# Fused cross-attention and low-rank FFN on one core: context transposes in unit 1, the second tile's output product in unit 2

**Trace summary.** The page is one execution under the profiler, slowest core; times in us unless marked ns, Lnnn a source line. Parts: engine busy times, 40 slices in busy tenths (PEclk is TensorE's granted clock), DMA queues, the critical chain, the costliest instruction groups (busy, mean ns, idle before and its releaser), DMA issues.

```text
span 616.6 us, 14596 instructions
## 1 busy us (share of the span) xinstructions
PE 532.1 (86%) x5918; PEld 467.3 (76%) x5918; DVE 421.2 (68%) x1086; ACT 196.4 (32%) x381; POOL 148.3 (24%) x114
## 2 busy tenths in 40 slices
PE   3687789798989899798989898889989898878965
PEld 3687678677978788687977797678978797657855
DVE  3953857758685768578686868477777768686643
ACT  1432344224422343143423442054313342322211
POOL 0504410407040512215040604033040604050010
PEclk9858899889998899998999899898999899997896
DMA  6720002001000200102000200110000000000000
GB/s 207 263 69 1 1 2 70 2 1 69 3 2 36 69 3 2 38 1 70 2 9 28 70 2 1 38 36 35 3 35 1 2 2 1 37 1 1 1 36 34
DMA packets 12637, 19.74 MB, mean 32 GB/s; under 512 B 3540, under 2 KB 3540, under 8 KB 12568
## 3 DMA queue, kind: packets, MB, share of 16 engines
q1 hardware_dynamic: 9928, 13.52, 6.4%
q10 hardware_dynamic: 2640, 5.24, 2.3%
HBM read 14.57 MB, written 4.19 MB: 30 GB/s over the span
## 4 chain that ended last, share of the span: by engine, by line
PE 68%; DVE 14%; issue 9%; ACT 6%; DMA 1%; POOL 0%; DVEq 0%; SPq 0%; ACTq 0%; POOLq 0%
PE fill L1011 37%; PE s_exp L1172 9%; PE o_ps L1111 7%; PE s_exp L1171 3%; PE turn L1158 2%; ACT prob L610 2%; DVE top L906 2%; ACT xn L541 2%; PE turn L1117 2%; PE s_max L1127 1%; PE fill L1086 1%; DVE actT_lo L710 1%; DVE shift L919 1%; DVE qk_masked L745 1%; PE s_exp L1011 1%
## 5 line engine op out<-in xcount | busy, mean ns | idle before, releaser
L610 ACT ACTIVATE prob<-s_exp 128x1024 f32<-128x1024 f32 x64 | 65.7, 1027 | 166.1 <-PE s_exp L1172 165.8
L436 POOL TENSOR_TENSOR k_top<-qk,chan_mask 128x1024 fp32r<-128x1024 f32 x32 | 65.8, 2056 | 210.2 <-ACT qk L519 176.4
L906 DVE TENSOR_REDUCE top<-s_max 128x16 f32<-128x1024 f32 x64 | 78.0, 1220 | 35.3 <-PE s_max L1127 30.5
L1172 PE MATMUL s_exp<-qk_masked 64*128 64x128 f32 x1024 | 94.4, 303 | 0.0
L1172 PEld LDWEIGHTS s_exp<-qk_masked 64*128 64x128 f32 x1024 | 81.1, 193 | 1.1
L1111 PEld LDWEIGHTS o_ps<-v_blk,prob 128*64 128x64 f32 x2048 | 66.1, 140 | 18.2 <-issue 9.6
L1111 PE MATMUL o_ps<-v_blk,prob 128*64 128x18 f32 x2048 | 72.4, 214 | 4.7 <-ACT prob L610 4.6
L475 POOL TENSOR_TENSOR x_y<-x_y,bf_row 128x512 f32<-128x512 f32 x16 | 20.0, 1269 | 212.7 <-DVE x_y L806 212.7
L1171 PE MATMUL s_exp<-shift,pick 64*128 64x128 bf16 x512 | 59.2, 221 | 5.9 <-DVE shift L919 5.8
L519 ACT ACTIVATE qk<-fill,bqk 128x256 f32<-128x256 f32 x64 | 28.6, 473 | 101.1 <-PE fill L1011 101.1
L743 DVE TENSOR_TENSOR qk_masked<-qk,chan_mask 128x1024 f32<-128x1024 f32 x32 | 48.4, 1512 | 11.4 <-ACT qk L519 11.4
(11 more groups left out here) (182 smaller groups left out, 1238.8 us busy)
## 6 DMA issues: line engine op xcount, KB each, us to landing
x_in<-in_x_dram SPq DMA_DIRECT2D x8, 512.0 KB, 3.6
c_in<-in_ctx_dram SPq DMA_DIRECT2D x8, 512.0 KB, 3.8
out_dram<-x_y SPq DMA_DIRECT2D x7, 512.0 KB, 2.8
qk<-in_L_xattn_Wk_dram ACTq DMA_DIRECT2D x1, 1024.0 KB, 5.6
qk_masked<-in_L_xattn_Wq_dram ACTq DMA_DIRECT2D x1, 1024.0 KB, 6.2
v_blk<-in_L_xattn_Wv_dram ACTq DMA_DIRECT2D x1, 1024.0 KB, 9.1
xbo_pair<-in_L_xattn_Wo_dram ACTq DMA_DIRECT2D x1, 1024.0 KB, 11.6
x_y<-in_L_ffn_W_dram ACTq DMA_DIRECT2D x1, 1024.0 KB, 14.1
```

The costliest lines, as they stand in the source:

```text
L436: nc.gpsimd.tensor_tensor(k_top[b % 2][:], k_sb[par][:, :, toks].unsqueeze(2).broadcast_to([P, KC, M, S]), chan_mask[:].unsqueeze(1).unsqu ...
L610: nc.scalar.activation(prob[:].rearrange("p a b c n -> p (a b c n)"), s_exp[:].rearrange("p a b c n -> p (a b c n)"), ACT.Exp, scale=SCALE)\
L906: nc.vector.tensor_reduce(top[:, :, 0:2 * M], s_max[:].rearrange("p r k m s -> p r (k m) s"), AX.X, ALU.max)\
L1172: last = mm(dst, k_chan[b % 2][rows, kb, 2 * mp:2 * mp + 2].rearrange("p m s -> p (m s)"), q_par[b % 2][rows, kb].rearrange("p a s -> p (a ...
```

**Starting point.**

| what | before |
|---|---|
| time, median of 3 runs | 615.74 us |
| the profiled execution's own time | 618.47 us |
| its span in the trace | 616.6 us |
| TensorE busy (matmuls) | 532.1 us, 86% |
| VectorE busy | 421.2 us, 68% |
| ScalarE busy | 196.4 us, 32% |
| GpSimd busy | 148.3 us, 24% |
| chain that ended last: PE, DVE | 68%, 14% |
| mean granted TensorE clock | 0.938 |

**Computes.**

```python
def xattn(q, k, v, Wq, bq, Wk, bk, Wv, bv, interference, amp, Wo, bo):
    def proj(x, W, bias):                       # -> b, head, s, dk, M
        y = (x @ W.T + bias).reshape(b, s, H, dk, M)
        return jnp.transpose(y, (0, 2, 1, 3, 4))
    def interfere(x):
        return x + 0.1 * amp[0] * jnp.einsum('bhsdi,hij->bhsdj', x, interference)
    qh, kh, vh = (interfere(proj(...)) for each of q, k, v)
    scores = jnp.einsum('bhqdm,bhkdm->bhqkm', qh, kh) / math.sqrt(dk)
    weights = jax.nn.softmax(scores, axis=3)
    out = jnp.einsum('bhqkm,bhkdm->bhqdm', weights, vh)
    return merge_heads(out) @ Wo.T + bo

def ffn(h, W, b, A, B, gate_w, gate_b):         # top-1 of four ranks 8, 16, 32, 64
    r = RANKS[argmax(h @ gate_w.T + gate_b)]    # for each token
    return h @ W.T + b + h @ A[:r].T @ B[:, :r].T

x = x + xattn(layernorm(x), ctx, ctx, ...)
x = x + ffn(layernorm(x), ...)
```

**Modification.** The pair `c0`, `c1` moves from the first slot of unit 2 to the second slot of unit 1, and `o1` moves from the second slot of unit 1 to the first slot of unit 2. The tables of the first and of the last group stay. The order of the fills was `o0 v0 v1 o1 c0 c1 k0 k1 ...` and becomes `o0 v0 v1 c0 c1 o1 k0 k1 ...`, so `c0` now takes bank 1, `c1` bank 0, and `o1` bank 1 again. ScalarE and VectorE work through the same table, each at its own place in a unit: VectorE does a first slot ahead of the shift, a second slot behind the output's norm, the layer norm steps and the masks.

```diff
--- before.py
+++ after.py
@@ -68,8 +68,8 @@
     LATE = tuple(f"W{n}{c}" for n in "of" for c in range(KC))
     EARLY = ("O0", "H0")
 
-    SLOTS = ((("o0",), ("v1",), ("c0", "c1"), ("x0", "x1"), ("q1",), ("h0", "h1"), ("k3",), ("f2",)),
-             (("v0",), ("o1",), ("k0", "k1"), ("q0",), ("k2",), ("f0", "f1"), ("xt0", "xt1"), ("f3",)))
+    SLOTS = ((("o0",), ("v1",), ("o1",), ("x0", "x1"), ("q1",), ("h0", "h1"), ("k3",), ("f2",)),
+             (("v0",), ("c0", "c1"), ("k0", "k1"), ("q0",), ("k2",), ("f0", "f1"), ("xt0", "xt1"), ("f3",)))
     ZERO_SLOTS = ((("Wo0", "Wo1"), ("Wo2", "Wo3"), ("x0", "x1"), (), ("c0", "c1"), ("Wf0",), ("Wf1",), ("k3",)),
                   (("v0",), ("v1",), ("q0",), ("q1",), ("k0",), ("k1",), ("k2",), ("Wf2", "Wf3")))
     LAST_SLOTS = (((), (), (), (), ("h0", "h1"), (), ("O0",), ("f3",)),
```

**Outcome.** Change in run time: +3.8%.

| | before (four runs) | changed (four runs) |
|---|---|---|
| median time | 616.17 us | 640.64 us (634.5 to 643.61) |
| ratio to before, 95% interval | | 1.0384 (1.0342 to 1.0425) |
| profiled execution, its span | 618.47 us, 616.6 us | 639.37 us, 637.6 us |
| TensorE, VectorE busy | 532.1, 421.2 us | 543.4, 430.8 us |
| GpSimd busy | 148.3 us | 156.2 us |

The change made the kernel 3.8% slower. The number of instructions is the same (14,596), and yet VectorE and GpSimd are busy for 9.6 and 7.9 us longer.

What follows compares the result with a forecast made beforehand. The prediction took TensorE to bound the kernel. It summed 615.7 us before, 0.6 for the pause coming back at o1 and 2 for the delayed reduction of maxima to 618 us, range 608 to 624.

Steps and rivals of the forecast that it cites:

- the removed pause (k0's wait for the context transposes) comes back at o1: Before o1: a wait of about 1.9 us for c0's PSUM bank replaces k0's pause, adding 6 x about 0.1 us.
- units 1 and 2 take TensorE as long as before: From unit 1's turn of maxima through o1: TensorE reaches k0 at 211.2, against 211.12 before.
- the clock falls during o1 and delays unit 2's shift, and that the masks then push the next reduction: Behind o1's pause: clock drops during o1, unit 2's shift comes over a microsecond later, VectorE's masks push the next reduction.
- the size of this push: At the reduction of maxima after unit 2's masks: up to 0.8 us a group, 5 us in all, 2 us counted likely.

**Why the prediction was wrong: the pause moved as foretold, but the collision behind it was not seen.**

The main cause: in the changed kernel VectorE ends unit 2 late, so that TensorE waits for it once more in unit 3 (2.73 us in three groups, 0.89 or 0.90 us in the other three), and its clock falls to half speed a second time in each group. Two things make VectorE late. It lost about 2 us of slack, since o1 at half speed now stands ahead of its shift. And moving o1 one unit later also moved GpSimd's chain, which starts when o1 is drained, from 207.15 to 210.70 us in the traced group, so that GpSimd's additions and roundings ran beside VectorE's two masks of unit 2. In even groups these took 4.5 us instead of 2.4, in odd groups 3.0 instead of 2.7. With only GpSimd's order changed, so that its work kept away from the masks, the changed kernel took 617.17 us instead of 640.64, no different from the kernel before (ratio 1.0022, 0.9987 to 1.0057). With only the masks moved one unit later it took 618.75 us.

- **That the removed pause (k0's wait for the context transposes) comes back at o1: right.** It was forecast at 1.9 us from 205.1 to 207.1; it measured 1.68 to 1.76 us, or 10.3 us in all against 11.6 us before. Its cause is that c0 is drained behind the Newton steps: with the draining put ahead of them there was no wait at o1.
- **That units 1 and 2 take TensorE as long as before: right.** From the turn of maxima in unit 1 to unit 2's `s_exp` it took 13.68 us before (201.96 to 215.64) and 13.70 us after (200.19 to 213.89). k0 itself started 1.5 us later behind the turn than forecast (10.7 us, not 9.2), since o1 now pays for the half speed that the two key blocks had paid for.
- **That the clock falls during o1 and delays unit 2's shift, and that the masks then push the next reduction: right in direction.** From the shift's start (210.89) to the next reduction, which found its scores just done (217.43), VectorE had 6.5 us before, since the key blocks ran slowly. With the half speed moved in front, the span from the shift (211.15) to the end of the scores (215.64) is 4.5 us. Slack of 2 us was lost. With masks that ran free of GpSimd (1.8 us) this cost nothing. In the odd groups, where the masks took only 0.3 us longer than before, the wait of 0.9 us and the second half-speed stretch came all the same.
- **The term that failed is the size of this push: "up to 0.8 us a group, 5 us in all", with 2 us counted.** It took the masks at the length they had before, and nothing in the sum followed GpSimd, whose start depends on the fill that was moved. In the traced group the reduction could start at 215.64 and started at 218.99, 3.35 us late. An estimate from the rows: with masks of 2.36 us, as before, it would have started at 216.93, so 1.3 us of the lateness come from the lost slack, already more than the 0.8, and 2.1 us from the longer masks. With it came a wait of 2.73 us and a second half-speed stretch. Without this wait and this stretch the whole loss was gone.
- **The second half-speed stretch was left out altogether.** The sum had one stretch in a group, at a new place; the trace has two, and the time that the granted clock was short of full (one less its mean, times the span) grew by 13.4 us, from 38.2 to 51.6, more than the waits did (11.0 us).

Neither part alone gives the 24 us. In the kernel before, GpSimd's chain held back until c0 was drained (206.5 us in the traced group, 3.8 us ahead of the masks, nearly as in the changed kernel) stretched the masks to the same 4.5 and 3.0 us and cost 5.4 us (621.03 against 615.61; ratio 1.0119, 1.0053 to 1.0185). There the reduction was 1.5 us late in the traced group, not 3.35, since the half-speed key blocks had delayed the scores too, and in the odd groups TensorE did not wait at all. In the new order with free masks nothing was lost. Only with both does VectorE end unit 2 over 3 us late, and that in the even groups. They also lost more: from one start of GpSimd's `x_y` to the next, the changed kernel took 5.2 and 6.3 us longer than the kernel before over groups 4 and 2, and 2.2 to 2.7 us over groups 1, 3 and 5. No run had the new order with masks of their old length, so what the lost slack would have cost by itself stays open.

How the two engines stop each other can be read off one group of the changed kernel. The first mask began at 214.57, while the last of GpSimd's four additions (the second one of `xbo_pair`) ran to 215.69, and it ended 1.1 us after that, at 216.78, about its free length of 1.2 us. `k_top`, GpSimd's next rounding, begun at 215.65, ended at 218.53, which is 1.75 us after the first mask, where alone it takes 1.9. The second mask, begun at 216.69, ended at 219.07, 0.54 us after `k_top`, where alone it takes 0.68. So each instruction ended as if it had waited for the other engine's to end, and had then run at its usual pace. In the Trainium skill, the page "SBUF — State Buffer", section "Who interferes with whom", states that a VectorE instruction with two inputs in SBUF contends with a GpSimd instruction that reads SBUF, and that the port pair which the two engines share is an exclusive lock. The trace agrees: the masks have two inputs in SBUF, while VectorE's low parts `cT_lo`, with one input in PSUM, took the same 1.29 us a pair beside `xbo_pair` in the kernel before (209.68, `xbo_pair` from 209.60) and beside an idle GpSimd in the changed kernel (204.46).

The pause that the change was seen to push along could be removed, but not by it alone. With c0 and c1 drained ahead of the Newton steps and unit 2's masks made a unit later, the changed kernel took 595.16 us, 3% under the kernel before. Either of these moves alone gave 618.2 and 618.8 us, since the pause went to the turn in unit 3 in one and stayed at o1 in the other.

How the 24 us divide between the waits and the second half-speed stretch stays open in part: the profiles show that the stretch follows the waits, but no run kept the one without the other.

**What to carry to other kernels.**

When a fill is moved, follow every engine that starts from its end, and not only the one that waits for it: draw where the others' work now lands, and against what. Here a pause for one late producer went to the next consumer when only the order of the consumers was changed. It went away when the producer's own queue was reordered as well: 20 us under the kernel before by two moves on top of the change, of which neither alone came under it. Beside a TensorE that pauses for 1.7 us, count the half-speed stretch that follows as much as the pause.

**What the runs showed of the hardware that was not expected.**

- Two engines lengthened single instructions in each other's way: the second mask took 0.68 us alone and 2.38 us beside `k_top`, the first 1.19 us alone and 2.21 us beside `xbo_pair`, and `k_top` 1.90 us alone and 2.88 us beside the masks. The total depended on how they met: the pair of masks took 4.5 us in even groups, and 3.0 us in odd groups (1.33 and 1.76 us), where the masks began 3.5 us behind `x_y` instead of 3.9.
- The granted clock fell from full speed (2.4 GHz) to half (1.2 GHz) after pauses that were shorter than the slow stretch that followed: after a pause of 1.68 us at o1 it was 0.50 from about 206 to 209.5 us, and the products of 512 columns came 0.43 us apart instead of 0.23. Two pauses of 0.89 and 0.90 us, 0.3 us apart, were followed by one as well; a single pause of 0.53 us at q0, or of 0.90 us there in the kernel with GpSimd kept away, was not.
